# All 33 weight chunks decoded on TensorE, by 16 products with two table entries stacked

## The edit

All 33 chunks go through TensorE, and the path of predicated copies is not used. The 128 partitions of a 0/1 matrix now hold 64 rows of indices twice: the upper half has 1 subtracted while the indices are compacted, so that one comparison with an even number tests the even value in the lower half and the odd value in the upper half. The matrix that TensorE multiplies by has two table entries stacked along its rows and the high and low parts side by side along its columns. So 8 such matrices and two column halves make 16 products for one chunk, where there were 32, and the result has the high part in PSUM partitions 0 to 63 and the low part in 64 to 127. Each chunk is then moved out by four ScalarE copies of 64 partitions instead of two of 128. Each comparison covers 1024 columns instead of 512. The indices of a chunk are loaded twice, once for each half of the partitions. MERGE is a new order with 199 steps of letter e and none of d; both strings are left out below.

```diff
--- before.py
+++ after.py
@@ -41,25 +41,27 @@
 GU_CHUNKS = 2 * OC
 CHUNKS = GU_CHUNKS + OC
 DEC = 512
-ONEHOT = 20
+ONEHOT = 33
 PICKED = CHUNKS - ONEHOT
 GROUPS = 4
-SETUP_P = 5
+PAIRS = LUT // 2
+R = P // 2
+SETUP_P = 7
 DOWN_PIECES = ((0, 4), (4, 8), (8, OC))
 
 MERGE = (
...
 
 
 def prepare_steps(b):
@@ -197,8 +199,10 @@
         id32 = sb("id32", [P, P], F32)
         lut_sb = sb("lut_sb", [P, LUT], F32)
         lut_d = sb("lut_d", [P, LUT // 2], F32)
-        onehot_src = sb("onehot_src", [P, DEC], F16)
-        lut_split = sb("lut_split", [P, 2, LUT], F16)
+        lut_pair = sb("lut_pair", [P, PAIRS], F32)
+        lut_split = sb("lut_split", [P, 2, PAIRS], F16)
+        rows2 = sb("rows2", [P, R], F32)
+        parity = sb("parity", [P, 1], F32)
         phalf = sb("phalf", [P, KD], F32)
         mhalf = sb("mhalf", [P, HQK], F32)
         rn = sb("rn", [P, HQK], F32)
@@ -240,7 +244,9 @@
 
         dec = sb("dec", [P, 3 * 4 * DEC], F32)
         dec_even, dec_odd = (dec[:, 4 * DEC * a:4 * DEC * (a + 1)].rearrange("p (e n) -> p e n", e=4) for a in range(2))
-        diag = [dec[:, (8 + 2 * a) * DEC:(10 + 2 * a) * DEC].bitcast(F16).rearrange("p (v n) -> p v n", v=LUT) for a in range(2)]
+        table = dec[:, 8 * DEC:9 * DEC].bitcast(F16).rearrange("p (v c) -> p v c", v=PAIRS)
+        onehot_src = dec[:, 9 * DEC:10 * DEC].bitcast(F16)
+        onehot_raw = [sil[:].rearrange("p a s -> p (a s)").bitcast(I32), dec[:, 10 * DEC:12 * DEC].bitcast(I32)]
 
         def tiles(a, dt=F32):
             a = a if dt == F32 else a.bitcast(dt)
@@ -273,9 +279,8 @@
         stage_b = region[0:2, 4096:4096 + NQKV + D]
         rowsel_sb = region[0:2, 6200:6201]
         quarter_sb = region[0:1, 6208:6208 + P]
-        onehot_raw = sil[:].bitcast(I32)
-        onehots = x3T[:].rearrange("p a k s -> p (a k) s")
-        stage_o = down[:, 0:KD * D]
+        onehots = x3T[:].rearrange("p a k s -> p (a k s)").rearrange("p (i v n) -> p i v n", i=2, v=2)
+        stage_o = dec[:, 0:KD * D]
 
         fb = pb("fb", [P, 4, 512], F32)
         qb = pb("qb", [P, 2, 512], F32)
@@ -360,13 +365,19 @@
 
         def wait_weights(engine, k):
             if k < ONEHOT:
-                engine.wait_ge(weight_hi, ONEHOT)
-                engine.wait_ge(weight_lo, ONEHOT)
+                engine.wait_ge(weight_hi, 2 * ONEHOT)
+                engine.wait_ge(weight_lo, 2 * ONEHOT)
             else:
                 engine.wait_ge(dec_lo, k + 1 - ONEHOT)
 
         def low_half(a):
             return a.bitcast(U16)[:, 0:2 * DEC:2]
+
+        def onehot_words(k):
+            return onehot_raw[k % 2].bitcast(U16)[:, 0:4 * DEC:2]
+
+        def onehot_loads(k):
+            return 32 * (k // 2 + 1) + (32 if k == CHUNKS - 1 else 0)
 
         def ffn_bank(j, n):
             n = n % (4 if j == B - 1 else 2)
@@ -398,7 +409,22 @@
                     return
                 if k >= 2:
                     sp.wait_ge(compact_ready, k - 1)
-                sp.dma_start(onehot_raw[:, k % 2, :].rearrange("p (k n) -> p k n", k=KD), index_source(k)).then_inc(onehot_idx[k % 2], 16)
+                for v in range(2):
+                    rows = onehot_raw[k % 2][R * v:R * v + R]
+                    if k < GU_CHUNKS:
+                        u, w = k // 2, k % 2
+                        sp.dma_start(rows.rearrange("r (x n) -> r x n", x=2 * KD)[:, :, 0:WIDTH[u]],
+                                     (gidx, uidx)[w].rearrange("(x r) n -> r x n", r=R)[:, :, P * u:P * u + WIDTH[u]]).then_inc(
+                                         onehot_idx[k % 2], 16)
+                    elif WIDTH[k - GU_CHUNKS] == P:
+                        sp.dma_start(rows.rearrange("r (a n) -> r a n", a=2),
+                                     didx[P * (k - GU_CHUNKS):P * (k - GU_CHUNKS) + P, :].rearrange("(a r) n -> r a n", a=2)).then_inc(
+                                         onehot_idx[k % 2], 16)
+                    else:
+                        for a in range(2):
+                            left = min(R, WIDTH[k - GU_CHUNKS] - R * a)
+                            first = P * (k - GU_CHUNKS) + R * a
+                            sp.dma_start(rows[0:left, DEC * a:DEC * a + DEC], didx[first:first + left, :]).then_inc(onehot_idx[k % 2], 16)
 
             def load_idx(k):
                 if k >= PICKED:
@@ -455,7 +481,7 @@
                     relayout(b, m)
                 elif kind == "side":
                     if b == 1:
-                        sp.wait_ge(dec_lo, PICKED)
+                        sp.wait_ge(setup_v, 7)
                         sp.wait_ge(onehot_used, GROUPS * ONEHOT)
                     elif b:
                         sp.wait_ge(uT_ready, KD * b)
@@ -519,6 +545,9 @@
                     nc.gpsimd.memset(quarter_h[:], 0.0).then_inc(setup_p, 1)
                     nc.gpsimd.memset(phalf[:], 0.5).then_inc(setup_p, 1)
                     nc.gpsimd.memset(mhalf[:], -0.5).then_inc(setup_p, 1)
+                    nc.gpsimd.memset(parity[:], 0.0).then_inc(setup_p, 1)
+                    pool.wait_ge(setup_p, SETUP_P - 1)
+                    nc.gpsimd.memset(parity[R:P], -1.0).then_inc(setup_p, 1)
                     pool.wait_ge(setup_p, SETUP_P)
                 elif kind == "stats":
                     rsqrt_rows(0, b + 1)
@@ -629,15 +658,28 @@
                 elif kind == "high":
                     high(b)
                 elif kind == "compact":
-                    act.wait_ge(onehot_idx[b % 2], 16 * (b // 2 + 1))
+                    act.wait_ge(onehot_idx[b % 2], onehot_loads(b))
                     if b:
                         act.wait_ge(onehot_ready, GROUPS * b)
-                    nc.scalar.activation(onehot_src[:], low_half(onehot_raw[:, b % 2, :]), ACT.Copy).then_inc(compact_ready, 1)
+                    else:
+                        act.wait_ge(setup_p, SETUP_P)
+                    words, halves = onehot_words(b), onehot_src.rearrange("p (a n) -> p a n", a=2)
+                    if b < GU_CHUNKS:
+                        words = words.rearrange("p (k a n) -> p a k n", k=KD, a=2)
+                        halves = halves.rearrange("p a (k n) -> p a k n", k=KD)
+                    else:
+                        words = words.rearrange("p (a n) -> p a n", a=2)
+                    nc.scalar.activation(halves, words, ACT.Identity, bias=parity[:]).then_inc(compact_ready, 1)
                 elif kind == "weight":
-                    dh, dl, _, _ = weight_target(b)
+                    dh, dl, rows, _ = weight_target(b)
                     act.wait_ge(onehot_used, GROUPS * b + GROUPS)
-                    for a, (dst, ready) in enumerate(((dh, weight_hi), (dl, weight_lo))):
-                        nc.scalar.activation(dst, cb[:, a, :].rearrange("p (k n) -> p k n", k=KD), ACT.Copy).then_inc(ready, 1)
+                    for a in range(2):
+                        left = min(R, rows - R * a)
+                        for part, (dst, ready) in enumerate(((dh, weight_hi), (dl, weight_lo))):
+                            src = cb[R * part:R * part + left, a, :]
+                            if b < GU_CHUNKS:
+                                src = src.rearrange("p (k n) -> p k n", k=KD)[:, :, 0:WIDTH[b // 2]]
+                            nc.scalar.activation(dst[R * a:R * a + left], src, ACT.Copy).then_inc(ready, 1)
                 elif kind == "norm":
                     normalize(0, b + 1, xa, xa)
                 elif kind == "weights" and m == 0:
@@ -667,7 +709,7 @@
                     nc.scalar.activation(o_rows(oT_h, m), mix_rows(), ACT.Copy).then_inc(o_hi, 1)
                 elif kind == "norm2":
                     if b == 1:
-                        act.wait_ge(dec_lo, PICKED)
+                        act.wait_ge(setup_v, 7)
                         act.wait_ge(onehot_used, GROUPS * ONEHOT)
                     elif b:
                         act.wait_ge(x2_out, 16 * b)
@@ -814,22 +856,25 @@
                     masks(0)
                 elif kind == "diagonals":
                     dve.wait_ge(id_in, 16)
-                    V.tensor_copy(lut_split[:, 0, :], lut_sb[:]).then_inc(diag_ready, 1)
-                    dve.wait_ge(diag_ready, 1)
-                    V.tensor_tensor(lut_split[:, 1, :], lut_sb[:], lut_split[:, 0, :], ALU.subtract).then_inc(diag_ready, 1)
+                    V.tensor_copy(lut_pair[0:R], lut_sb[0:R, 0:LUT:2]).then_inc(diag_ready, 1)
+                    V.tensor_copy(lut_pair[R:P], lut_sb[R:P, 1:LUT:2]).then_inc(diag_ready, 1)
+                    V.tensor_tensor(rows2[:], id32[:, 0:R], id32[:, R:P], ALU.add).then_inc(diag_ready, 1)
+                    dve.wait_ge(diag_ready, 2)
+                    V.tensor_copy(lut_split[:, 0, :], lut_pair[:]).then_inc(diag_ready, 1)
+                    dve.wait_ge(diag_ready, 4)
+                    V.tensor_tensor(lut_split[:, 1, :], lut_pair[:], lut_split[:, 0, :], ALU.subtract).then_inc(diag_ready, 1)
+                    dve.wait_ge(diag_ready, 5)
```

(37 more changed lines are left out.)

## The computation

```python
def _ghost_linear(x, idx, lut):
    w = lut[idx]
    return jnp.einsum('bsh,oh->bso', x, w)
gate = _ghost_linear(x, gate_idx, lut)   # gate_idx, up_idx: (1376, 512)
up = _ghost_linear(x, up_idx, lut)
h = jax.nn.silu(gate) * up
return _ghost_linear(h, down_idx, lut)   # down_idx: (512, 1376)

x = x + attention(layernorm(x))
x = x + quantized_products(layernorm(x), fside, ctx)
x = x + ffn(layernorm(x), lut, gate_idx, up_idx, down_idx)
```

## Baseline

| | |
|---|---|
| time, median of 3 | 852.5 us (850.99 to 853.8) |
| profiled execution | 850.35 us, span 848.6 us |
| TensorE matmul busy | 775.5 us, 91% of the span |
| VectorE busy | 545.0 us, 64% |
| ScalarE busy | 324.3 us, 38% |
| last decoding product | before 360 us |

### Profiler output for the unedited kernel

One profiled execution on the slowest core, in us unless ns is written; L12 is line 12 of the kernel. 1 busy time (PEld: TensorE's weight loads), 2 busy tenths in 40 slices (PEclk: granted clock), 3 DMA queues, 4 the chain that ended last, 5 costly groups with the idle time before them and its releaser, 6 DMA issues.

```text
span 848.6 us, 13577 instructions
## 1 busy us (share of the span) xinstructions
PE 775.5 (91%) x5584; PEld 389.9 (46%) x5584; DVE 545.0 (64%) x1073; ACT 324.3 (38%) x526; POOL 179.1 (21%) x121
## 2 busy tenths in 40 slices
PE   2779898778979799999999979999999999999988
PEld 1334443435434344554555445555454455444443
DVE  6858768997989998666865547556735746521100
ACT  6534443745655654443423233324131333212210
POOL 1153201132112100313443013514400212102210
PEclk9999999989999999999999999999999999999999
DMA  8201213211221203212012631102116010410011
GB/s 316 81 22 49 75 51 111 88 38 38 64 63 36 84 4 149 100 50 63 19 58 63 201 103 58 39 25 62 40 40 235 1 51 0 162 38 1 1 37 63
DMA packets 57868, 58.90 MB, mean 69 GB/s; under 512 B 21097, under 2 KB 35946, under 8 KB 57806
## 3 DMA queue, kind: packets, MB, share of 16 engines
q1 hardware_dynamic: 57806, 58.04, 21.6%
HBM read 43.34 MB, written 14.68 MB: 68 GB/s over the span
## 4 chain that ended last, share of the span: by engine, by line
PE 70%; DVE 14%; issue 7%; DMA 3%; ACT 3%; POOL 1%; SPq 1%; POOLq 0%; DVEq 0%; ACTq 0%
PE cb L995 32%; PE fb L995 16%; PE cb L1016 9%; DVE x3T L831 3%; DVE dec L778 3%; PE qb L1103 2%; PE fb L1049 2%; PE qb L1121 2%; PE fb L1056 1%; DMA xa<-xperm 1%; PE fb L1065 1%; PE qb L1000 1%; PE qb L1088 1%; DMA x_dram<-xa 1%; PE qb L1130 1%
## 5 line engine op out<-in xcount | busy, mean ns | idle before, releaser
L1016 PE MATMUL cb<-x3T,dec 128*128 128x512 f16 x640 | 156.6, 401 | 40.6 <-DVE x3T L831 40.4
L1016 PEld LDWEIGHTS cb<-x3T,dec 128*128 128x128 f16 x640 | 63.4, 102 | 124.1 <-DVE x3T L831 32.3
L995 PE MATMUL cb<-down,hT 128*128 128x512 f16 (+1 forms) x462 | 103.1, 379 | 2.7 <-POOL hT L547 2.7
L531 POOL TENSOR_TENSOR rn<-rn,mhalf 128x24 f32<-128x24 f32 x16 | 71.5, 4468 | 145.4 <-DVE rn L861 145.4
L995 PE MATMUL cb<-x3T,gate_h 128*128 128x512 f16 (+1 forms) x312 | 94.0, 383 | 5.5 <-DVE sil L980 5.4
L547 POOL TENSOR_TENSOR hT<-sil,hT 128x512 f16<-128x512 f32 (+1 forms) x44 | 51.7, 1176 | 203.5 <-ACT hT L617 203.5
L995 PE MATMUL cb<-x3T,up_h 128*128 128x512 f16 (+1 forms) x312 | 92.8, 379 | 0.0
L995 PE MATMUL fb<-wqkv_h,xnT 128*128 128x512 f16 x256 | 82.4, 383 | 0.0
L831 DVE TENSOR_SCALAR x3T<-onehot_src 128x512 f16<-128x512 f16 x320 | 70.1, 285 | 8.4 <-PE cb L1016 8.0
L995 PEld LDWEIGHTS cb<-down,hT 128*128 128x128 f16 (+1 forms) x462 | 44.7, 98 | 55.5 <-POOL hT L547 3.5
L617 ACT ACTIVATE hT<-sil 128x512 f16<-128x512 f32 (+1 forms) x44 | 27.7, 629 | 87.8 <-DVE sil L975 87.8
(11 more groups left out here) (164 smaller groups left out, 1207.3 us busy)
## 6 DMA issues: line engine op xcount, KB each, us to landing
xa<-xperm SPq DMA_DIRECT2D x16, 256.0 KB, 3.7
xa<-xnat SPq DMA_DIRECT2D x4, 1024.0 KB, 5.2
x_dram<-xa SPq DMA_DIRECT2D x16, 256.0 KB, 3.2
sil<-x_dram SPq DMA_DIRECT2D x16, 256.0 KB, 2.7
out<-sil SPq DMA_DIRECT2D x16, 256.0 KB, 2.1
dec<-sideT SPq DMA_DIRECT2D x3, 1024.0 KB, 5.6
dec<-side SPq DMA_DIRECT2D x3, 1024.0 KB, 6.7
dec<-x_dram SPq DMA_DIRECT2D x3, 1024.0 KB, 5.4
```

The costliest lines, as they stand in the source:

```text
L531: nc.gpsimd.tensor_tensor(rn[:], rn[:], mhalf[:], ALU.pow).then_inc(rn_ready, 1)
L995: last = T.matmul(dst, a, b, start=start and n == 1, stop=stop and n == total)
L1016: last = T.matmul(cb[:, a, :], diag[a][:, 4 * m + v, :], onehots[:, 4 * (g % 2) + v, :], start=m + v == 0, stop=4 * m + v == LUT - 1)
```

## On the chip

Run time went up by 3.9%.

The changed kernel takes 885.6 us (884.2 to 888.9, 4 runs), the kernel before 853.2 us in the same runs: ratio 1.0387 (95% interval 1.035 to 1.0425), slower by 3.9%. The profiled execution took 885.4 us with a span of 883.6 us.

A forecast was written before the change was run, and what follows sets the result against it. It took TensorE, busy 91% of the span, as the bound, with the serial chain fitting under the 350 us decoding stage: 852.5 - 27 + 1 or 2 for longer gaps = 827 us, 8 in 10 between 806 and 850.

The forecast's parts named there:

- the products fall from 640 to 528, and their 27 us come off the time nearly whole: TensorE, decoding stage: 528 products instead of 640 at an unchanged 0.245 us each remove 27 us, taken nearly whole as gain.
- the loop fits under the stage, if the other work fills TensorE's gaps: Decoding stage: serial chain, 4.4 us a chunk without products, 275 us for 33 chunks with them, fits under 350 us.
- VectorE ends at least 20 us lighter: VectorE, decoding: loses 39 predicated copies, 56.3 us, plus masks and low parts; comparisons grow; net at least 20 us less.
- ScalarE about even: ScalarE, decoding: 13 more compactions and four evictions a chunk instead of two, against 104 table lines fewer, about even.
- 95 to 116 us for the comparisons: VectorE, decoding: comparisons go from 70.1 us to at most 116, more likely about 95.
- The slower way that was named: Decoding stage: other work in in-order queues stretches the chain to 11 us a chunk, kernel about 875 us; slower 0.15.

## Review

### Why the prediction was wrong

The forecast was 827 us, 25 less than before; the kernel takes 885.6, 32 more. The main cause is this. Decoding one chunk is a closed serial loop through three engines (16 products, four evictions, the compaction of the next chunk, its first comparisons, 8.2 us at full clock). The change sends 33 chunks through it one after another. With the lower clock of some chunks and the other work that stands in the same in-order queues a chunk takes 11.1 us, so that the first FFN starts at 374.5 us instead of 335.7. What is added to the loop or taken out of it arrives at the end, in good part: doing each compaction twice, 1.15 us more of ScalarE in each chunk, made the kernel 37.9 us slower, though ScalarE was idle half of the stage. (That this is 33 x 1.15 is in part luck: up to the eighth compaction only 1.1 us were lost in all, and later chunks lost more than 1.15 each, as their products also ran at a lower clock.) Two evictions of 128 partitions instead of four of 64 in each chunk, on ScalarE alone and without sorting the high and low parts, took 29.8 us off; compacting ahead of the evictions from a second buffer took 23.0 us off. The decoding stage holds the whole loss, since behind the first gate product the kernel before needs 512.9 us and the changed one 509.1.

- The step "the products fall from 640 to 528, and their 27 us come off the time nearly whole" failed twice. First in size: the group fell by 8.4 us, from 156.6 to 148.2, as a product took 0.281 us instead of 0.245 at a lower granted clock (0.90 over the stage, 0.96 before). Second in place: TensorE was busy 82% of the stage before, but its products did not set the stage's end. With the stacked form for the first 20 chunks alone, in the old order, TensorE did 42 us less in the stage and the kernel took 854.4 us, 0.4% more than before.
- The step "the loop fits under the stage, if the other work fills TensorE's gaps" failed, and with it the sign. Its parts were sized well: 4.4 us of evictions, compaction and comparisons were forecast and 4.5 measured. The sum, 275 us for 33 loops under a stage of 350, left out two things. The products of 13 of the 33 chunks ran partly at the lower clock and took 6.0 us from first to last instead of 4.1. And each queue is in order: other work does not only fill gaps, it stands in front of the loop's parts. Together that is 2.8 us a chunk, at most 25 us of it in all by the clock, and 33 x 11.1 = 366 us don't fit under 335.7.
- "VectorE ends at least 20 us lighter" was right (501.3 us busy after 545.0), and so was "ScalarE about even" (328.9 after 324.3) and 95 to 116 us for the comparisons (103.2). None of it made the kernel faster. VectorE, busy 84% of the stage, looked like a bound; with it at 63% the stage was longer.
- The slower way that was named, 11 us a chunk, decoding until some 380 us and 875 us in all, is what happened: 11.1 us, 374.5 us and 885.6 us. It was given 0.15, as a bad case. The trace of before had a sign of it: a chunk of 32 products took (315.1 - 9.8) / 19 = 16.1 us, against a loop of 3.0 + 157 / 20 = 10.9, so that 5 us of other work or waits came on top of each. How much of that was due to the order of steps is not known.
- The new order of the steps is not shown to be a cause: all 33 chunks in the old order, with the steps of both decoders turned into stacked ones, took 993.7 us, 108 more than in the new one. Whether a still better order for 33 chunks exists was not tried, and an order can lessen what other work adds to the loop.

How the 38.8 us split over the loop's parts stays open, because the parts aren't additive. Leaving out half of the products removed 51 us of product time and gave back 30.9, as the rest then went at the pace of the comparisons (the time from first to last product of a chunk fell from 4.8 us to 3.7). Removing 45.6 us of evictions gave back 29.8.

### What to carry to other kernels

Where work of many small chunks goes around through several engines, count the loop of one chunk (every part, start to start, with the queues' other work) times the number of chunks, and compare that with the stage before any busy time is subtracted; here a stage with no engine over 73% became 39 us longer. To shorten such a loop, take parts out of it (a second buffer, an earlier issue, fewer and wider moves) without giving another engine a wait for the loop's end. Moving two of the four evictions to VectorE, idle for 37% of the stage, shortened that part by 1.2 us a chunk and cost 24 us. A saving on the busiest engine is worth testing alone first: halving TensorE's products in the 20 chunks that it decoded before was worth nothing.

### What the runs showed of the hardware

An eviction from PSUM by ScalarE takes as long for 64 partitions as for 128 (0.591 us against 0.596, both of 512 columns), so splitting the rows in halves doubled the number of evictions at the same cost each. The Trainium skill, VectorE: DVE Perf Modes, section The TRN2 errata, has for such a move 172 cycles and one for each column at 1.2 GHz; by it the estimate is (172 + 512) / 1.2 = 570 ns, whatever the partitions, and the trace agrees within 5%.

With less work for TensorE, what was left of it ran slower. Two chunks of the changed kernel, one at a lowered and one at full clock (span of the stretch, busy time of TensorE's products, its weight loads, VectorE, ScalarE, GpSimd, granted clock, share of the DMA engines, GB/s):

```profile
132.10:137.40 5.30, 5.25 (x18) 1.93 (x18) 2.96 (x7) 0.88 (x2) 0.00 (x0) 0.68 0.47 99
...
167.80:171.60 3.80, 3.77 (x16) 1.37 (x16) 3.20 (x8) 0.00 (x0) 0.00 (x0) 1.00 0.67 140
```

The same 16 products take 5.3 us at a granted clock of 0.68, part of the stretch at 1.2 and part at 2.4 GHz, and 3.8 us at 1.00. TensorE had stood idle for 2.9 us just before the first of them and for 1.7 us before the second. One product took 0.245 us in the 20 chunks with the full clock all through and 0.335 in the 13 others. Over the whole decoding stage the granted clock was 0.96 before, 0.90 in the changed kernel, 0.87 with 20 stacked chunks, 0.85 with each compaction twice and 0.83 with half of the products, where TensorE was busy 82, 73, 69, 71 and 69% of it: roughly lower where it had less to do or more to wait for. The Trainium skill, TensorE: Matmul & The Clock Gate, Part 1, states that the clock has only these two levels and that activity raises it. The trace agrees: the granted share in its records is either 0.5 or 1.0, and the shares above go the same way as the activity.
